# Keeping 17 weight chunks in their staging buffers between two passes, and issuing the first transposes from ScalarE

## The diff under test

Pass 1 of gate/up is reordered so that 8 gate chunks come last, and pass 2 begins with these; pass 1 of wd ends with the 9 chunks that pass 2 starts with. These 17 aren't loaded again. Their pass 1 on ScalarE writes to a scratch tile, and all 9 of wd are summed on VectorE. ScalarE issues the transposes of x for tiles 1 and 2 and, in four quarters during tile 1, the transpose of h for tile 0; SyncE issues the rest.

```diff
@@ -40,28 +40,44 @@
 
 
 CH = []
+_last8 = [(1, 0, _r, 0) for _r in range(N_KEEP[0])]
 for _w in (0, 1):
     for _r in range(NHC):
         for _c in range(4):
-            CH.append((1, _w, _r, _c))
+            if (1, _w, _r, _c) not in _last8:
+                CH.append((1, _w, _r, _c))
+CH += _last8
 for _c in range(4):
     for _w in (0, 1):
         for _r in range(NHC):
             CH.append((2, _w, _r, _c))
 for _r in range(NOC):
-    CH.append((1, 2, _r, 0))
+    CH.append((1, 2, (_r + N_KEEP[1]) % NOC, 0))
 for _r in range(NOC):
     CH.append((2, 2, _r, 0))
 NCH = len(CH)
+NGU1 = 64
+NGU2 = 128
+ND1 = 160
+KEPT = {}
+for _k in range(N_KEEP[0]):
+    KEPT[NGU1 + _k] = NGU1 - N_KEEP[0] + _k
+for _k in range(N_KEEP[1]):
+    KEPT[ND1 + _k] = ND1 - N_KEEP[1] + _k
+for _i, _j in KEPT.items():
+    assert CH[_i][1:] == CH[_j][1:]
 ABS_COL = {}
 ON_ACT = {}
 QUANT = [(0, 0)]
 FREE = {}
+SUMMED = []
 _cv = _ca = _cq = _cw = 0
+_col = [0, 32, 64]
 for _i, (_p, _w, _r, _c) in enumerate(CH):
     if _p == 1:
-        ABS_COL[_i] = _cv + _ca
-        ON_ACT[_i] = _i % 2 == 1
+        ABS_COL[_i] = _col[_w]
+        _col[_w] += 1
+        ON_ACT[_i] = _i % 2 == 1 and not (_i > NGU2 and _i in KEPT.values())
         if ON_ACT[_i]:
             _ca += 1
             FREE[_i] = ("waa", _ca)
@@ -78,22 +94,34 @@
             _cw += 1
             FREE[_i] = ("wqv", _cw)
         QUANT.append((_cq, _cw))
-NGU1 = 64
-NGU2 = 128
-ND1 = 160
+    if _i in (NGU1 - 1, ND1 - 1):
+        SUMMED.append((_cv, _ca))
+
 
 
 SLOT, USE, PREV = [], [], []
-_cnt, _last = [0] * NST, [None] * NST
+_cnt, _free = [0] * NST, [-1] * NST
 for _i in range(NCH):
-    _s = _i % NST if _i < ND1 else _i % NSTL
-    if ND1 <= _i < NSTM:
-        _s = (0, 9, 1, 10, 2, 11, 3, 12, 4)[_i % 9]
+    if _i in KEPT:
+        SLOT.append(SLOT[KEPT[_i]])
+        USE.append(USE[KEPT[_i]])
+        PREV.append(None)
+        continue
+    if _i < ND1:
+        _may = range(NST)
+    else:
+        _may = range(5)
+    if _i in KEPT.values() and _i >= NGU2 or ND1 <= _i < ND1 + 16:
+        _may = (0, 1, 2, 3, 4, 9, 10, 11, 12)
+    _s = min(_may, key=lambda z: (_free[z], z))
     SLOT.append(_s)
-    PREV.append(_last[_s])
+    PREV.append(_free[_s])
     _cnt[_s] += 1
     USE.append(_cnt[_s])
-    _last[_s] = _i
+    _free[_s] = _i
+    for _a, _b in KEPT.items():
+        if _b == _i:
+            _free[_s] = _a
 
 
 
@@ -144,6 +172,13 @@
 SEMS += ["od%d" % i for i in range(NX)]
 SEMS += ["tq0", "tq1", "th0", "th1"]
 
+
+
+def turned(t):
+
+    return 16 * (t // 2 + 1) + (48 if t % 2 == 0 else 0)
+
+
 KB = 1024
 BASE = 16512
 
@@ -179,11 +214,12 @@
     vtok = at("vtok", 128, [P, NT, DH], F32R)
     pt = at("pt", 144, [P, 3, 2, 512], F32R)
     mrow = at("mrow", 156, [P, 2, 512], F32R)
-    wst = [at("wst%d" % i, 160 + 4 * i if i < NSTL else 64 + 4 * (i - NSTL),
+    wst = [at("wst%d" % i, 160 + 4 * i if i < 5 else 64 + 4 * (i - 5),
               [P, 1024], F32) for i in range(NST)]
     wof = at("wof", 184, [P, D], F32)
     wqkv = at("wqkv", 188, [P, NHC, 3 * DH], F32R)
     vt = at("vt", 200, [P, 512], F32R)
+    junk = at("junk", 200, [P, 1024], F16)
     rsrow = at("rsrow", 202, [1, 512], F32)
 
     h = at("h", 112, [P, FF], F32)
@@ -264,13 +300,19 @@
                          ).then_inc(sm["xl%d" % (t % NX)], 16)
 
         def w_load(i):
+            if i in KEPT:
+                return
             _, w, r, c = CH[i]
-            if PREV[i] is not None:
+            if PREV[i] >= 0:
                 sem, n = FREE[PREV[i]]
                 sy.wait_ge(sm[sem], n)
             sy.dma_start(out=wst[SLOT[i]][:],
                          in_=wsrc[w][r * P:(r + 1) * P, c * 1024:(c + 1) * 1024]
                          ).then_inc(sm["wl%d" % SLOT[i]], 16)
+
+        def ready(i, here):
+
+            return i < NCH and (i in KEPT or PREV[i] < here)
 
         def turn_x(t):
 
@@ -298,15 +340,15 @@
         for b in range(NQB):
             for j in range(16):
 
-                here = ATT_CH[(b, j)][0] if ATT_CH[(b, j)] else 0
-                while n_ld < N_ATT and (PREV[n_ld] is None or PREV[n_ld] < here):
+                here = ATT_CH[(b, j)][0] if ATT_CH[(b, j)] else -1
+                while ready(n_ld, here):
                     w_load(n_ld)
                     n_ld += 1
                 if b == NQB - 1 and j == 2:
                     x_load(0)
                 if b == NQB - 1 and j == 13:
                     turn_x(0)
-        while n_ld < N_ATT or PREV[n_ld] < N_ATT:
+        while ready(n_ld, N_ATT):
             w_load(n_ld)
             n_ld += 1
         for t in (1, 2, 3):
@@ -314,19 +356,25 @@
         for t in range(NT):
             for ob in range(NOB):
                 for i in FFN_CH.get((t, ob), []):
-                    while n_ld < NCH and PREV[n_ld] < i:
+                    while ready(n_ld, i):
                         w_load(n_ld)
                         n_ld += 1
                 while (t, ob) == (2, 3) and n_ld < NCH:
                     w_load(n_ld)
                     n_ld += 1
-                if ob == 2 and t >= 1:
+                if ob == 4 and t == 2:
+
+                    sy.wait_ge(sm["tq0"], 32)
+                    sy.wait_ge(sm["tq1"], 16)
+                    sy.wait_ge(sm["th0"], turned(0))
+                    turn_h(1)
+                if ob == 2 and t >= 3:
                     turn_h(t - 1)
                 if t >= 2 and ob == (7 if t == 2 else 3):
                     x_load(t + 2)
                 if ob == 4 and t >= LAG + 1:
                     store(t - LAG - 1)
-                if ob == 6 and t + 1 < NT:
+                if ob == 6 and t >= 2 and t + 1 < NT:
                     turn_x(t + 1)
         turn_h(NT - 1)
         for u in range(NT - LAG - 1, NT):
@@ -456,9 +504,6 @@
             if ON_ACT[i]:
                 return
             if CH[i][0] == 2:
-                if i >= NSTM and i - 3 < NSTM:
-
-                    v.wait_ge(sm["wq"], QUANT[NSTM - 96][0])
                 v.wait_ge(sm["wz"], FREE[i][1])
                 v.tensor_scalar(chunk_dst(i), wst[SLOT[i]][:], MAGIC, None, ALU.subtract,
                                 saturate=False).then_inc(sm["wqv"], 1)
@@ -470,8 +515,9 @@
 
         def w_sum(lo, hi):
 
-            v.wait_ge(sm["wav"], (hi - (64 if hi > 64 else 0)) // 2)
-            v.wait_ge(sm["waa"], (hi - (64 if hi > 64 else 0)) // 2)
+            k = 0 if hi == NGU1 else 1
+            v.wait_ge(sm["wav"], SUMMED[k][0])
+            v.wait_ge(sm["waa"], SUMMED[k][1])
             a, b = (0, 2) if hi == NGU1 else (2, 3)
             v.tensor_reduce(wacc[:, a:b],
                             wpar[:, 32 * a:32 * b].rearrange("p (w k) -> p w k", k=32),
@@ -584,7 +630,7 @@
                                       hs[:, 4:5], ALU.mult, ALU.add))
 
             if t >= 1:
-                v.wait_ge(sm["th%d" % ((t - 1) % 2)], 16 * ((t - 1) // 2 + 1))
+                v.wait_ge(sm["th%d" % ((t - 1) % 2)], turned(t - 1))
             v.wait_ge(sm["vst"], n_st[0])
             st(v.tensor_scalar(hf[:], h[:], hs[:, 3:4], MAG16, ALU.mult, ALU.add))
             v.wait_ge(sm["vst"], n_st[0])
@@ -655,14 +701,19 @@
             if p == 1 and ON_ACT[i]:
                 k = ABS_COL[i]
                 s.wait_ge(sm["wl%d" % SLOT[i]], 16 * USE[i])
-                s.activation(wst[SLOT[i]][:], wst[SLOT[i]][:], ACTF.Abs,
+
+                dst = junk if i in KEPT.values() else wst[SLOT[i]]
+                if i in KEPT.values():
+                    s.wait_ge(sm["waa"], FREE[i][1] - 1)
+                s.activation(dst[:], wst[SLOT[i]][:], ACTF.Abs,
                              bias=0.0, scale=1.0, accum_out=wpar[:, k:k + 1]
                              ).then_inc(sm["waa"], 1)
 
         def chunk_sign(i):
-            if i >= NSTM and i - 3 < NSTM:
-
-                s.wait_ge(sm["wqv"], QUANT[NSTM - 96][1])
+            if i == ND1 + 16:
+
+                s.wait_ge(sm["wqv"], QUANT[ND1 + 16 - 96][1])
+                s.wait_ge(sm["wq"], QUANT[ND1 + 16 - 96][0])
             s.wait_ge(sm["wy"], i - (NGU1 if i < NGU2 else 96) + 1)
             s.activation(chunk_dst(i), wst[SLOT[i]][:], ACTF.Sign,
                          bias=nmag[:], scale=1.0, saturate=False
@@ -724,6 +775,19 @@
                              ).then_inc(sm["sil"], 1)
                 if (t, ob) in FFN_CH:
                     chunks(FFN_CH[(t, ob)])
+                if t == 1 and ob in (2, 3, 4, 5):
+
+                    s.wait_ge(sm["hf"], 1)
+                    q = ob - 2
+                    s.dma_start_transpose(out=hqT[:, 0, 8 * q:8 * q + 8, :],
+                                          in_=hf[:, 1024 * q:1024 * (q + 1)]
+                                          ).then_inc(sm["th0"], 16)
+                if t < 2 and ob == 6:
+                    s.wait_ge(sm["xf"], t + 2)
+                    if t == 0:
+                        s.wait_ge(sm["tq0"], 16)
```

(7 more changed lines are left out.)

## The program it belongs to

```python
def _weight_quant(w):
    scale = 1.0 / jnp.clip(jnp.mean(jnp.abs(w)), 1e-05)
    wq = jnp.clip(jnp.round(w * scale), -1.0, 1.0) / scale
    return w + jax.lax.stop_gradient(wq - w)

def _act_quant(x):
    scale = 127.0 / jnp.clip(jnp.max(jnp.abs(x), axis=-1, keepdims=True), 1e-05)
    xq = jnp.clip(jnp.round(x * scale), -128.0, 127.0) / scale
    return x + jax.lax.stop_gradient(xq - x)

def _bitlinear(x, w):
    return jnp.einsum('bsi,oi->bso', _act_quant(x), _weight_quant(w))

q, k, v = x @ w_q, x @ w_k, x @ w_v              # x: 8 x 4096 x 1024, head of 128
A = softmax(q @ k.T / sqrt(128))
x = layernorm(x + ((A @ v) * head_dim_mask) @ w_o)
gate = silu(_bitlinear(x, w_gate))               # 1024 -> 4096
up = _bitlinear(x, w_up)
x = layernorm(x + _bitlinear(gate * up, w_down)) # 4096 -> 1024
```

## The kernel as it stood

| what | value |
|---|---|
| time, median of 3 runs | 1764.5 us (1763.65 to 1765.48) |
| the profiled execution: time, span | 1763.32 us, 1761.8 us |
| spans of cores 0 to 7 | 1760.8, 1752.8, 1760.0, 1753.8, 1761.8, 1754.8, 1761.2, 1753.7 us |
| TensorE busy | 1713.3 us, 97% |
| VectorE, ScalarE, GpSimd busy | 1084.1, 459.6, 182.0 us |
| TensorE busy, core 4, 400 to 460 us | 46.03 of 60 us |
| TensorE busy, core 5, 400 to 460 us | 51.49 of 60 us |
| steady gate or up block of 8 matmuls (chain of waits) | 1.73 us each |
| steady x transpose, issue to landing | 3.1 us |
| issue of the last h transpose on SyncE, loads over | 4.85 us |
| HBM read | 136.32 MB |

### Its profile

The page is one execution under the profiler, slowest core; times in us unless marked ns, Lnnn a source line. Parts: engine busy times, 40 slices in busy tenths (PEclk is TensorE's granted clock), DMA queues, the critical chain, the costliest instruction groups (busy, mean ns, idle before and its releaser), DMA issues.

```text
span 1761.8 us, 23514 instructions; the slowest of 8 cores (1752.8 to 1761.8 us)
## 1 busy us (share of the span) xinstructions
PE 1713.3 (97%) x7812; PEld 870.3 (49%) x7812; DVE 1084.1 (62%) x1906; ACT 459.6 (26%) x604; POOL 182.0 (10%) x202
## 2 busy tenths in 40 slices
PE   6999999998899999999999999999999999999997
PEld 4766676663344444444444444444444444444443
DVE  2588777746666666655555656666666666666642
ACT  2377787774411111111111111111111111111110
POOL 1000399014300000000000000000000000000000
PEclk9999999999999999999999999999999999999999
DMA  9999899976622222222222322222222222222112
GB/s 297 314 290 278 235 290 281 281 219 181 172 66 54 60 55 54 55 55 54 55 55 63 65 63 61 55 55 54 55 55 63 58 55 56 59 55 55 42 36 60
DMA packets 204885, 196.56 MB, mean 112 GB/s; under 512 B 170336, under 2 KB 170336, under 8 KB 203744
## 3 DMA queue, kind: packets, MB, share of 16 engines
q1 hardware_dynamic: 202896, 176.71, 37.4%
q0 software_dynamic: 1872, 18.35, 3.3%
HBM read 136.32 MB, written 16.78 MB: 87 GB/s over the span
## 4 chain that ended last, share of the span: by engine, by line
PE 82%; DVE 7%; issue 4%; DMA 3%; POOL 2%; SPq 1%; ACT 1%; DVEq 0%; POOLq 0%; ACTq 0%
PE ps_y L889 25%; PE ps_a L912 21%; PE ps_a L905 20%; PE ps_m L741 3%; PE ps_a L853 3%; PE ps_a L855 2%; PE ps_y L836 2%; PE ps_y L830 2%; POOL wst L370 1%; DVE h L565 1%; DMA xb<-x 1%; PE ps_a L802 1%; DVE xb L504 1%; PE ps_a L812 1%; DMA xts<-xT 1%
## 5 line engine op out<-in xcount | busy, mean ns | idle before, releaser
L905 PE MATMUL ps_a<-wg,xq 128*128 128x512 fp8e4 x2048 | 485.9, 380 | 9.7 <-DMA xq<-xf 7.6
L912 PE MATMUL ps_a<-wu,xq 128*128 128x512 fp8e4 x2048 | 485.6, 380 | 6.4 <-DVE h L565 5.4
L722 ACT ACTIVATE sg<-ps_a,sgu 128x512 f32<-128x512 f32 x256 | 175.7, 687 | 1088.2 <-PE ps_a L905 1078.4
L889 PE MATMUL ps_y<-wd,hqT 128*128 128x512 fp8e4 x2048 | 447.2, 379 | 3.5 <-DVE xb L551 3.5
L565 DVE TENSOR_TENSOR h<-sg,ps_a 128x512 f32<-128x512 f32 x256 | 175.3, 685 | 422.5 <-PE ps_a L912 400.7
L912 PEld LDWEIGHTS ps_a<-wu,xq 128*128 128x128 f16 x2048 | 199.6, 98 | 252.8 <-issue 19.5
L905 PEld LDWEIGHTS ps_a<-wg,xq 128*128 128x128 f16 x2048 | 198.1, 98 | 253.9 <-issue 21.6
L889 PEld LDWEIGHTS ps_y<-wd,hqT 128*128 128x128 f16 x2048 | 200.2, 98 | 245.6 <-issue 4.4
L440 DVE TENSOR_REDUCE mpar<-ps_m 128x1 f32<-128x512 f32 x256 | 170.9, 687 | 83.5 <-PE ps_m L741 81.6
L568 DVE TENSOR_REDUCE hmx<-h 128x1 f32<-128x512 f32 x256 | 175.7, 686 | 27.5 <-DVE h L565 1.4
L364 POOL TENSOR_TENSOR rst<-vep,mhalf 128x1 f32<-128x1 f32 x64 | 35.1, 548 | 1335.3 <-DVE vep L498 1335.3
(11 more groups left out here) (84 smaller groups left out, 968.3 us busy)
## 6 DMA issues: line engine op xcount, KB each, us to landing
wst<-wgT SPq DMA_DIRECT2D x64, 512.0 KB, 6.8
wst<-wuT SPq DMA_DIRECT2D x64, 512.0 KB, 6.3
wst<-wdT SPq DMA_DIRECT2D x64, 512.0 KB, 6.2
xb<-x SPq DMA_DIRECT2D x32, 512.0 KB, 3.9
out<-xb SPq DMA_DIRECT2D x32, 512.0 KB, 2.6
xts<-xT POOLq DMA_DIRECT2D x7, 2048.0 KB, 19.1
xts<-xT POOLq DMA_DIRECT2D x4, 512.0 KB, 12.4
wqkv<-w_qkv POOLq DMA_DIRECT2D x1, 1536.0 KB, 9.7
```

The lines of the kernel that those rows point to most:

```text
L722: s.activation(sg[:, k % 2, :], ps_a[:, k % 2, :], ACTF.Silu, bias=0.0, scale=sgu[:, t % 4, 0:1]).then_inc(sm["sil"], 1)
L889: i = pe.matmul(ps_y[:, hf_, :], hqT[:, t % 2, oc, :], wd8[:, oc, hf_ * 512:(hf_ + 1) * 512], start=(oc == 0), stop=(oc == NOC - 1))
L905: i = pe.matmul(ps_a[:, k % 2, :], xq[:, t % 2, ic, :], wg8[:, ic, ob * 512:(ob + 1) * 512], start=(ic == 0), stop=(ic == NHC - 1))
L912: i = pe.matmul(ps_a[:, 2 + k % 2, :], xq[:, t % 2, ic, :], wu8[:, ic, ob * 512:(ob + 1) * 512], start=(ic == 0), stop=(ic == NHC - 1))
```

## Timing with the edit

Change in run time: +0.56%.

The changed kernel takes 1775.9 us (median of 6 runs) against 1765.6 us for the kernel before; the ratio is 1.0056 with a 95% interval of 1.0041 to 1.0071. It is slower by about 10 us, 0.6%.

The account below looks back on a forecast made before the run. The prediction took TensorE as the bound: 1764.5 us, less 15.5 us regained in the first two feed-forward tiles, plus 3.7 us for the later wd sum, gave 1752.7 us. It forecast 1753 us, range 1747 to 1761 us.

Parts of the forecast that it names:

- The bound and the place: TensorE bounds the kernel; its only large idle stretch where the change acts is the first two feed-forward tiles.
- What comes back: Feed-forward tiles 0 and 1: with nine wd chunks kept, 15 to 16 of 18 us lost come back.
- The late x transpose: Before feed-forward tile 2: the transposed x comes 7.63 us late, counted within the 18 us loss.
- the issues from ScalarE: Tile 1: each h transpose quarter costs ScalarE 1.2 to 2.6 us, so not all 18 us are regained.
- strongest way to slower: Tile 1: transposes hold ScalarE 2.6 us each, losing what loads gave back; about 1769 us; chance of slower 0.07.
- The wd sum: End of attention: five more absolute sums on VectorE move the sum to about 382.8 us; TensorE stops some 3.7 us.
- The gate chunks: Inside attention: eight kept gate chunks save DMA time, but TensorE doesn't wait for weights there, so nothing gained.

## Looking back

### Why the prediction was wrong

The main cause of the measured 10 us is the issue of tile 0's h transpose by ScalarE in quarters over four blocks of tile 1. Three of them were issued 3 to 8 us ahead of the x transpose of tile 2 on the same queue, while SyncE's weight loads went on on another. That transpose then took 14.8 us to land on the slowest core, where the slowest core before the change had 6.2 us, and TensorE stood 12.5 us for it. With all transposes back on SyncE and the rest of the change left in, it landed in 3.7 to 5.1 us on the eight cores and the kernel took 1764.3 us in place of 1775.2 us, 10.9 us less; with only the h transpose back on SyncE it took 1766.2 us. The second cause is the shift of the last absolute sums to VectorE: 6.3 us with the transposes on SyncE (1764.3 against 1758.0 us), 4.2 us with them on ScalarE (1775.2 against 1771.0 us). Against both stand the kept chunks, which alone gave 8.3 us (1758.0 us against 1766.3 us before).

How the quarters make the x transpose late is only in part known. On two cores of the changed kernel, with the same order of issues, it landed in 5.3 and 5.7 us, and on one core of the run with all four quarters issued some 10 us ahead it took 11.2 us. On the slowest core the two queues together moved 145 GB/s while it was under way, on a core where it was quick 376 GB/s. So what stands ahead on the queue and what the other queue carries both seem to count; no run separates them.

Point by point:

- **The bound and the place.** The prediction took TensorE as the bound and the first two feed-forward tiles, with the end of attention, as the place. That was right; after tile 2 starts, the slowest cores differ by 1.8 us.
- **What comes back (the step that failed first).** It put all 18 us lost in tiles 0 and 1 down to second loads that come late, and 15 to 16 us of them as regained. GpSimd's waits for second loads of wd did fall, from 29.9 us to 12.9 us on the slowest cores, but the kept chunks alone, with sums and issues as before, gave 8.3 us. TensorE's stops for h stayed: with the kept chunks alone 2.9 to 3.0 us in tile 0 and 0.9 to 2.4 us in tile 1, and 4.07 to 4.36 us in tile 0 of the changed kernel, with matmuls at the low clock behind them. They don't hang on loads: GpSimd stood 13.0 us for a variance with its chunks behind it in its list, ScalarE then 4.2 us, VectorE 3.4 us. With GpSimd's chunks put ahead of that wait and nothing else altered the kernel went from 1758.0 to 1752.8 us. The prediction read the long total wait of GpSimd for loads (29.9 us), and didn't ask which of its waits the stopped matmuls hang on.
- **The late x transpose (the step that failed worst).** It counted the 7.63 us that TensorE waited for the transposed x of tile 2 among what goes away. That wait grew to 12.5 us. The prediction priced the issues from ScalarE by ScalarE's own time, 1.2 to 2.6 us a quarter (measured: 1.24 to 2.98 us on that core, so that price was good), and never asked what is ahead of the x transpose and beside it on the queues once it moves. Its strongest way to slower, that the issues hold ScalarE and slow tile 1 to 1769 us, had the right part of the change and the wrong mechanism: with the issues spread as the change has them, TensorE's stops for h in tile 1 were 1.33 to 2.16 us over the cores, against 0.90 to 1.66 us with all transposes on SyncE, so ScalarE's time cost some 0.5 us at most. Only when all four quarters were issued in one block did it show more, in stops for the Silu of up to 2.74 us.
- **The wd sum.** With more absolute sums of wd on VectorE, their total, which TensorE waits for at the end of attention, was forecast at 382.8 us with a stop of 3.7 us; it came at 382.23 us with a stop of 2.85 us. The mechanism was right and its price too low: TensorE's granted clock was 0.50 for 6 us behind the stop, and tile 0 started 6.1 us later on the slowest core, 4.7 us on the mean of the eight. The prediction had counted slow matmuls behind the stop before tile 2, and counted none behind the stop that it added.
- **The gate chunks.** Keeping eight gate chunks during attention was forecast to bring nothing. No run has them apart. Between 180 and 220 us, where they are left out, the DMA traffic of core 1 fell from 230 to 128 GB/s, and TensorE was busy 39.11 and 39.14 us of the 40: it gained nothing there, as was forecast.

Two things beside this. In tile 0 of the changed kernel (core 3) the small tensor_scalar for the Silu scale takes 1.00 us while GpSimd works through 12 chunks in a row; in tile 1, where GpSimd stands idle at that moment, it takes 0.23 us. The Trainium skill, SBUF — State Buffer, section "Who interferes with whom", says that some VectorE operations, among them tensor_scalar in certain forms, and GpSimd can lock each other out of a shared port pair for whole instructions. By that rule, the trace agrees. With GpSimd's chunks put first the same instruction still took 0.85 us (core 4), and the stops for h were gone: this lockout is not what ended them.

The new waits of SyncE ahead of its first h transpose make it start only when those of ScalarE have landed. The Trainium skill, DMA: Bandwidth & Descriptors, section "Silent corruption: two transposing streams in flight at once", asks for this: the transposes of one queue must have landed before another queue's first one starts. No run here had transposes of two queues in flight at once.

### What to carry to other kernels

Before the issue of a transfer that the bounding engine waits for is moved to another queue, list what is ahead of it there at that moment and what the other queues carry beside it, and look at every core: the same order of issues gave 5.3 us on one core and 14.8 us on another. Trace each stop of the bounding engine back link by link before it is credited to a large wait elsewhere; an engine that waits for its next item in order may hold back work that was ready long before. And price a stop of TensorE with the clock that it loses, here 6.0 us on core 3, and 4.7 us on the mean of the cores, for a stop of 2.85 us.

### What the runs showed of the hardware

- After a stop of 2.85 us the granted clock was 0.50 from 382 to 388 us (core 3 of the changed kernel), though TensorE was busy 5.52 of these 6 us; before the stop and from 391 us on it was 0.97 to 1.00.
- Transposes are dear in DMA time. From 453 to 459 us, core 4 of the changed kernel had 0.51 MB of transposes in 38.2% of its 16 engines' time, 223 GB/s of that time, and 1.75 MB of weight loads in 73.7%, 396 GB/s; on core 3, where all was slower, it was 94 and 153 GB/s. The Trainium skill, Advanced Engine Details and Errata, section "X-Bar Transpose (TRN2)", has transposes as fast as regular transfers; beside loads of weights they are not here, and the measurement decides.
- Two queues at work at once can move less than one. From 453 to 459 us, transposes on ScalarE's queue and loads on SyncE's gave 111 to 376 GB/s by core; with all on SyncE's queue the cores had 233 to 300 GB/s in the same stretch.
- The x transpose of tile 2, 256 KB, needed very different times from issue to landing. Over the eight cores it was 3.1 to 6.2 us before the change, 3.7 to 5.1 us with all transposes on SyncE, 4.8 to 7.3 us alone on ScalarE's queue, 4.6 to 11.2 us there with the four quarters issued some 10 us ahead of it, and 5.3 to 14.8 us with three quarters just ahead.
- The time of an issue isn't fixed: on core 3 of the changed kernel the second quarter held ScalarE's queue 1.24 us, 9 us after the first, and the third, right behind it, 2.98 us; three in a row held it 8.79 us on core 4 of the run with all quarters in one block.
